# First tiles of two experts taken into the last routing steps of a fused attention and mixture-of-experts layer

**Trace summary.** One profiled execution on the slowest core, in us unless ns is written; L12 is line 12 of the kernel. 1 busy time (PEld: TensorE's weight loads), 2 busy tenths in 40 slices (PEclk: granted clock), 3 DMA queues, 4 the chain that ended last, 5 costly groups with the idle time before them and its releaser, 6 DMA issues.

```text
span 375.5 us, 9705 instructions
## 1 busy us (share of the span) xinstructions
PE 328.7 (88%) x3384; PEld 306.9 (82%) x3385; DVE 269.1 (72%) x713; ACT 193.5 (52%) x375; POOL 129.8 (35%) x169
## 2 busy tenths in 40 slices
PE   7398888988972289999999999999999999999990
PEld 7366777767752279999999999999999999999990
DVE  3626788988665148878887889879798888885560
ACT  2479897778912023664346533664356523663340
POOL 2431257455466400334213332333124431333213
PEclk9779999999996579999999999999999999999996
DMA  6998345164122247235639347284229422333112
GB/s 182 309 292 254 90 165 177 52 214 169 58 86 85 87 102 236 28 58 147 191 44 286 62 110 227 28 246 105 42 28 266 99 42 39 60 56 53 35 24 28
DMA packets 35028, 45.63 MB, mean 122 GB/s; under 512 B 3136, under 2 KB 30784, under 8 KB 34880
## 3 DMA queue, kind: packets, MB, share of 16 engines
q1 hardware_dynamic: 24184, 30.30, 27.6%
q0 software_dynamic: 7088, 9.51, 14.3%
q10 hardware_dynamic: 3735, 5.55, 4.7%
HBM read 29.49 MB, written 15.86 MB: 121 GB/s over the span
## 4 chain that ended last, share of the span: by engine, by line
PE 72%; DVE 9%; POOL 7%; issue 6%; DMA 3%; ACT 2%; SPq 0%; POOLq 0%; DVEq 0%
PE bank L1026 29%; PE bank L1039 19%; PE bank L1045 10%; PE bank L862 4%; POOL slot_rows L338 4%; PE bank L887 3%; PE bank L935 2%; PE bank L905 2%; POOL rstd L323 2%; PE bank L914 2%; DVE bn L532 1%; DMA x_all<-x 1%; DVE x_all L584 1%; ACT probs L443 1%; PE bank L957 1%
## 5 line engine op out<-in xcount | busy, mean ns | idle before, releaser
L516 ACT ACTIVATE hid_parts<-bank,b_in_now 128x256 fp32r<-128x256 f32 x152 | 66.3, 508 | 124.7 <-PE bank L1026 124.7
L398 POOL DMA_INDIRECT out<-y_sb,dest_i x38 | 68.9, 1814 | 173.2 <-DVE y_sb L840 167.4
L1026 PE MATMUL bank<-xs_t,w_in_sb 128*128 128x256 f32 x912 | 112.1, 282 | 3.2 <-issue 3.0
L1026 PEld LDWEIGHTS bank<-xs_t,w_in_sb 128*128 128x128 f32 x912 | 109.4, 189 | 4.9 <-issue 4.3
L1039 PE MATMUL bank<-w_out_sb,hid_parts 128*128 128x256 f32 x608 | 76.7, 283 | 0.0
L1039 PEld LDWEIGHTS bank<-w_out_sb,hid_parts 128*128 128x128 f32 x608 | 73.3, 189 | 0.0
L516 ACT ACTIVATE hid<-bank,b_in_now 128x256 f32<-128x256 f32 x152 | 66.9, 520 | 0.0
L811 DVE TENSOR_TENSOR hid_parts<-hid,hid_parts 128x512 fp32r<-128x512 f32 x76 | 51.9, 685 | 10.9 <-ACT hid L516 10.7
L1045 PE MATMUL bank<-w_out_sb,hid_parts 128*128 128x256 f32 x304 | 39.0, 281 | 0.0
L1045 PEld LDWEIGHTS bank<-w_out_sb,hid_parts 128*128 128x128 f32 x304 | 37.3, 188 | 0.0
L443 ACT ACTIVATE probs<-bank,scal 120x2048 f32<-120x2048 f32 x16 | 31.4, 1964 | 10.1 <-PE bank L887 10.1
(11 more groups left out here) (119 smaller groups left out, 371.2 us busy)
## 6 DMA issues: line engine op xcount, KB each, us to landing
w_in_raw<-w_in SPq DMA_DIRECT2D x6, 1024.0 KB, 5.9
w_out_raw<-w_out SPq DMA_DIRECT2D x6, 1024.0 KB, 9.5
xs<-slot_rows SPq DMA_DIRECT2D x20, 260.0 KB
slot_rows<-pad SPq DMA_DIRECT2D x16, 260.0 KB, 5.8
out<-x_all SPq DMA_DIRECT2D x8, 256.0 KB, 3.4
w_in_raw<-w_in ACTq DMA_DIRECT2D x2, 1024.0 KB, 5.4
w_out_raw<-w_out ACTq DMA_DIRECT2D x2, 1024.0 KB, 7.9
keys_raw<-keys_dram SPq DMA_DIRECT2D x8, 240.0 KB, 10.7
```

What stands on the lines that cost most here:

```text
L398: pool.indirect_dma_start(out=out, out_offset=bass.IndirectOffsetOnAxis(ap=dest_i[:, s:s + 1], axis=0), in_=y_sb[:, s, :], in_offset=None, ...
L516: ins = act.activation(out[:, m + k, :], HB[m // 2][:, k * SLOT:(k + 1) * SLOT], ACT.Gelu, bias=b_in_now[i][:, m + k:m + k + 1])
L1026: ins = pe.matmul(HB[m // 2][:, (m % 2) * SLOT:(m % 2 + 1) * SLOT], w_in_sb[i][:, w_part, c, m * P:(m + 1) * P], xs_t[:, x_part, c, :], st ...
```

**Starting point.**

| | us |
|---|---|
| median of three runs | 379.09 |
| lowest, highest | 376.65, 379.96 |
| the profiled execution's own time | 377.35 |
| its span in the profile | 375.5 |
| TensorE matmul busy | 328.7 (88%) |
| VectorE busy | 269.1 (72%) |
| ScalarE busy | 193.5 (52%) |
| GpSimd busy | 129.8 (35%) |

**Task.**

```python
h = layernorm(x)                                   # x: (8, 256, 256)
q, k, v = 16 heads of h, ctx, ctx                  # ctx: (8, 120, 256), 16 wide each
logits = tanh(einsum(q, k) * scale / sqrt(16)) * exp(log_C)
attn = softmax(where(mask, -inf, logits))
x = x + tanh(g_xattn[0]) * (heads(attn @ v) @ W_out.T)

t = layernorm(x)
top_w, top_idx = top_k(t @ W_gate, 2)              # 2 of 8 experts for each of 2048 tokens
combine = scatter(softmax(top_w), top_idx)
for e in range(8):
    y = gelu(t @ W_in[e] + b_in[e]) @ W_out[e] + b_out[e]    # 256 -> 1024 -> 256
    out = out + combine[..., e, None] * y
x = x + tanh(g_ffn[0]) * out
```

**Patch.** Experts 0 and 1 get a first tile of their own. After five of the eight batches are routed, the next free slot of both experts is raised to the start of their second tile if it is below it (a maximum), so that the first tile's contents are fixed; its unused slots hold padding written at the start. SyncE loads tile 0 (expert 0) once the sends of five batches have landed, and tile 1 (expert 1) after it. The last batch's steps on TensorE, ScalarE and VectorE are written out with the products, Gelus and subtractions of those two tiles between them. The weights of expert 1 are split before its first tile, the high parts by ScalarE. The plan then counts tiles from 2 on; expert 0 needs at least one more tile and the others at least two. The per-expert loops of TensorE are unrolled over the eight experts; VectorE's pairs shift by one. The matmuls that only kept TensorE running before the first tile go. The exponential of the gate gap is e to the power of the gap on GpSimd where it was an exponential on ScalarE.

```diff
     NPAIR = E // 2
-    CAP = TOK + SLOT
+    CAP = TOK + 2 * SLOT
+    EARLY = 2
+    CLOSED = B - 3
...
+        def rank_bank(b):
+            return AT if b < LATE else bank[:, 6 + b - LATE, :]
         def gate_bank(b):
...
+            return rank_bank(b)[:, 0:ST * E].rearrange("p (s e) -> p s e", s=ST)
...
             sp.wait_ge(pad_done, 2 + SS)
-            for e in range(E):
-                sp.dma_start(slots_view[e, 1], pad[:, :, :]).then_inc(second_out, 16)
-            for b in range(B):
+            for e in range(EARLY):
+                sp.dma_start(slots_view[e, 0], pad[:, :, :]).then_inc(front_out, 16)
+            for e in range(1, E):
+                sp.dma_start(slots_view[e, 2], pad[:, :, :]).then_inc(second_out, 16)
+            def base_rows(b):
...
+            for b in range(B - 2):
+                base_rows(b)
+            for i in range(2):
+                sp.wait_ge(sent[i], 16 * TOPK * ST * ((CLOSED + 1 - i) // 2))
+            sp.wait_ge(klo_done, B // 2)
+            sp.wait_ge(xs_free, 1)
+            sp.dma_start(xs[:, :, :], slots_view[0, 0]).then_inc(xs_in, 16)
+            base_rows(B - 2)
+            sp.wait_ge(xs_free, 2)
+            sp.dma_start(xs[:, :, :], slots_view[1, 0]).then_inc(xs_in, 16)
+            base_rows(B - 1)
+            sp.wait_ge(w_split, 1)
+            sp.dma_start(w_in_raw[0][:, :, :], w_in_view[2]).then_inc(w_in_in[0], 16)
+            sp.dma_start(w_out_raw[0][:, :, :], w_out_view[2]).then_inc(w_out_in[0], 16)
...
                     sp.wait_ge(xs_free, first + t + 1)
-                    sp.dma_start(xs[:, :, :], slots_view[e, t]).then_inc(xs_in, 16)
+                    sp.dma_start(xs[:, :, :], slots_view[e, t + 1]).then_inc(xs_in, 16)
...
-            with sp.Fori(0, NPAIR - 1) as i:
+            slots_then(0, 0, weights=False)
+            load_slots(1)
+            end_with_pad(sp, 2, pad_out)
+            sp.wait_ge(next_low, 2 * DC)
+            sp.dma_start(w_in_raw[1][:, :, :], w_in_view[3]).then_inc(w_in_in[1], 16)
+            sp.dma_start(w_out_raw[1][:, :, :], w_out_view[3]).then_inc(w_out_in[1], 16)
+            with sp.Fori(1, NPAIR - 1) as i:
...
+            def choice(b):
+                pool.wait_ge(gap_done, b + 1)
+                pool.tensor_tensor(egap[:, :], euler[:, :], gap[:, :], ALU.pow).then_inc(egap_done, 1)
...
+                pool.wait_ge(egap_done, b + 1)
...
             def step(b):
+                if 0 <= b - 2:
+                    choice(b - 2)
...
             iota = dict(base=0, allow_small_or_imprecise_dtypes=True)
-            pool.iota(base[:, 0, :], [[CAP, E]], channel_multiplier=0, **iota)
-            pool.iota(first_row[:, :], [[CAP, E]], channel_multiplier=0, **iota)
+            free = dict(iota, base=SLOT)
+            pool.iota(base[:, 0, 0:EARLY], [[CAP, EARLY]], channel_multiplier=0, **iota)
+            pool.iota(base[:, 0, EARLY:E], [[CAP, E - EARLY]], channel_multiplier=0, **dict(iota, base=EARLY * CAP + SLOT))
+            pool.iota(first_row[:, :], [[CAP, E]], channel_multiplier=0, **free)
+            pool.memset(least[:, 0:1], 1.0)
+            pool.memset(least[:, 1:E], float(LEAST))
...
                            ).then_inc(y_sent, 16)
+            pool.wait_ge(front_out, 16 * EARLY)
             step(2)
-            pool.wait_ge(second_out, 16 * E)
+            pool.wait_ge(second_out, 16 * (E - 1))
...
-            pool.wait_ge(plan_done, 1)
...
                 for s in range(SS):
-                    after = value(pool, t * SS + (s + 2))
-                    pool.wait_ge(plan_done, 1)
-                    pool.wait_ge(y_sb_done, after)
+                    if later(t, EARLY):
+                        after = value(pool, t * SS + (s + 2))
+                        pool.wait_ge(plan_done, 1)
+                        pool.wait_ge(y_sb_done, after)
+                    else:
+                        pool.wait_ge(y_sb_done, t * SS + (s + 2))
...
+            for t in range(EARLY):
+                results(t)
+            pool.wait_ge(plan_done, 1)
...
-            def choice(b):
-                act.wait_ge(gap_done, b + 1)
-                if b >= 1:
-                    act.wait_ge(pay_done, b)
-                act.activation(egap[:, :], gap[:, :], ACT.Exp).then_inc(egap_done, 1)
...
                     bounded(b, 1)
-                if 0 <= b - 2:
-                    choice(b - 2)
...
             act.dma_start(w_out_raw[1][:, :, :], w_out_view[1]).then_inc(w_out_in[1], 16)
-            for b in range(6, B + 2):
+            for b in range(6, B):
...
+            act.wait_ge(av_done, 2 * B)
+            act.wait_ge(w_in_in[1], 16)
+            act.activation(w_in_sb[1][:, 0, :, :], w_in_raw[1][:, :, :], ACT.Copy).then_inc(next_high, 1)
+            xn2_turned(B - 2)
+            act.wait_ge(w_out_in[1], 16)
+            act.activation(w_out_sb[1][:, 0, :, :], w_out_raw[1][:, :, :], ACT.Copy).then_inc(next_high, 1)
+            act.activation(warm[:, :], scal2[:, 0:1], ACT.Gelu)
+            def gelus(i, t, pairs):
+                for m in pairs:
+                    act.wait_ge(h_done, t * HP + (m + 1))
+                    for out, done in ((hid_parts[:, 0], gelu_high), (hid, gelu_full)):
+                        for k in range(2):
+                            ins = act.activation(out[:, 2 * m + k, :], HB[m][:, k * SLOT:(k + 1) * SLOT],
+                                                 ACT.Gelu, bias=b_in_now[i][:, 2 * m + k:2 * m + k + 1])
+                        ins.then_inc(done, 1)
+            act.wait_ge(b_in_done, EARLY)
+            gelus(0, 0, (0,))
+            xn2_turned(B - 1)
+            gelus(0, 0, (1, 2, 3))
+            gelus(1, 1, range(HP))
...
                 with act.Fori(first, end) as t:
-                    for m in range(0, FC, 2):
...
+                    gelus(i, t, range(HP))
             act.wait_ge(plan_done, 1)
-            act.activation(warm[:, :], scal2[:, 0:1], ACT.Gelu)
...
                 dve.wait_ge(rank_done, after)
+                if b == CLOSED:
+                    dve.wait_ge(closed, 1)
...
                 dve.tensor_copy(slot_i[i][:, :, :], slot_f[:, :, :]).then_inc(slots_done, 1)
+                if after == CLOSED:
+                    dve.wait_ge(rank_read, after)
+                    dve.tensor_tensor(base[:, 0, 0:EARLY], base[:, 0, 0:EARLY], first_row[:, 0:EARLY], ALU.max
+                                      ).then_inc(closed, 1)
...
                 if b == 7:
+                    dve.wait_ge(bias_in, 32)
+                    for e in range(EARLY):
+                        b_in_of(e, e)
...
                 raw, high, low = half_of_w_in(i, c)
-                dve.wait_ge(w_in_high, t + 2)
+                dve.wait_ge(hid_low, t * HP + 1)
...
                 raw, high, low = half_of_w_out(i, c)
-                dve.wait_ge(w_out_high, t + 2)
+                dve.wait_ge(hid_low, t * HP + 2)
...
                     slots(b - 2)
+                if b == B - 1:
+                    invert(b)
...
             dve.wait_ge(consts_done, 1)
-            for b in range(2, B + 2):
+            for b in range(2, B):
...
-            dve.wait_ge(rank_read, B)
...
-            link(dve.tensor_scalar(n_tiles[:, :], n_tiles[:, :], float(LEAST), None, ALU.max))
...
-            link(dve.tensor_tensor(start[:, :], n_scan[:, :], n_tiles[:, :], ALU.subtract))
...
+            def make_plan():
+                dve.wait_ge(rank_read, B)
...
+                link(dve.tensor_tensor(n_tiles[:, :], n_tiles[:, :], least[:, :], ALU.max))
+                link(dve.tensor_tensor_scan(n_scan[:, :], ones[:, 0:E], n_tiles[:, :], float(EARLY), ALU.mult, ALU.add))
...
                 dve.wait_ge(tx_done, t + 1)
-                turned_x = XT.rearrange("p (c q) -> p c q", c=DC)
+                turned_x = (XT if later(t, 1) else HB[HP - 1]).rearrange("p (c q) -> p c q", c=DC)
...
+            def low(m, t):
+                dve.wait_ge(gelu_full, t * HP + (m + 1))
+                dve.tensor_tensor(hid_parts[:, 1, 2 * m:2 * m + 2, :], hid[:, 2 * m:2 * m + 2, :],
+                                  hid_parts[:, 0, 2 * m:2 * m + 2, :], ALU.subtract).then_inc(hid_low, 1)
+            def rows_out(e, t, splits=False):
+                dve.wait_ge(meta_step, 5 * t + 5)
+                for s in range(SS):
+                    ins = dve.tensor_scalar(b_wgt[:, s, :], b_out_sb[:, bass.ds(e, 1), :].squeeze(1),
+                                            wgt[:, s:s + 1], None, ALU.mult)
+                ins.then_inc(b_wgt_done, 1)
+                dve.wait_ge(y_sent, t * (16 * SS) + 16)
+                ins = dve.tensor_copy(dest_i[:, :], dest_f[:, :])
+                if not splits:
+                    ins.then_inc(w_split, 1)
+                dve.wait_ge(b_wgt_done, t + 1)
+                for s in range(SS):
+                    dve.wait_ge(y_done, t * SS + (s + 1))
```

(217 more changed lines are left out.)

27 lines of the change are left out of this document (2 added, 25 removed).

**Effect.** The edit saved 6.0% of the run time.

The changed kernel takes 355.38 us (median of four runs, 354.99 to 357.05) against 378.61 us for the kernel before (four runs, 376.65 to 379.96). The ratio is 0.940, interval 0.9367 to 0.9434: 23.2 us less. The direction was forecast; the time lies 2.6 us under the low end of the range.

What follows compares the result with a forecast made beforehand. No throughput bound in the routing gap, TensorE back to back after it: from 105.5 us, 9 us steps, 24 us tiles, 4 to 5 us waits, 1 to 2 us low clock; third tile 16 us earlier, so 363 us, range 358 to 369.5.

Steps and rivals of the forecast that it cites:

- No tile is added: Expert tiles: closing two first tiles after five batches adds no tile; expert 1 has at least 513 rows, expert 0 two tiles.
- The way to the other side: Expert tiles: bad row splits give both experts one more padded tile, 2 times 12.2 us, 387 us; slower by over 1%: 0.03.
- The third tile near 144.5 us: TensorE after the two early tiles: the third tile starts near 144.5 us instead of 160.61 us, 16 us less.
- the short routing steps: TensorE after the attention: turns, spread, projection, gates and ranks take some 9 us.
- 4 to 5 us of waits: TensorE between attention and third tile: projection and gates wait on VectorE's chain, tile 0's second product on the last ranks.
- the low clock: TensorE between attention and third tile: products that start at the low clock add 1 to 2 us.
- a start at 105.5 us: End of the attention: tile 0's rows can be loaded then, so TensorE has work from about 105.5 us on.
- The unrolled loops should move under 1 us: TensorE's per-expert loops: unrolling them should change the time by under 1 us.
- The power should move under 1 us: Gate gap exponential, done as a power on GpSimd: should change the time by under 1 us.
- The rows of tile 2 are there in time: Load of the third tile: its rows are sent by about 130 us, in time for its start.

**Why the forecast had the direction and missed the range.**

**What caused the gain.** 23.2 us were won. The main cause is that TensorE computes the first tiles of two experts while GpSimd sends the last batch's rows and these land: 11.2 of the 23.2 us. With the tiles held back until all rows had landed, the kernel took 371.5 us; let run directly behind the last ranks, 360.3 us; taken between the last batch's routing steps as well, 355.4 us. Where the tiles were held back, TensorE stood still for 10.73 us waiting for the sends. The parts, each from one kernel to the next; in another order they could come out somewhat differently:

| Kernel | us | step |
|---|---|---|
| before, runs beside the experiments | 378.2 | |
| with TensorE's expert loops unrolled | 374.8 | -3.4 |
| with two tiles closed and loaded early, weights early, power on GpSimd, tiles behind the landed sends | 371.5 | -3.3 |
| tiles directly behind the last ranks | 360.3 | -11.2 |
| tiles between the routing steps too (the change) | 355.4 | -4.9 |

**No tile is added: right.** The forecast held that closing two first tiles early pads no further tile. The tiles keep 912 matmuls of the first product in both profiles, so 19 tiles of 48. Closing two first tiles after five batches cost no padded tile. The way to the other side, two padded tiles for 24 us, did not occur.

**The third tile near 144.5 us: 2.8 us too late.** It started at 141.67 us, 18.9 us earlier than the 160.61 us before. The forecast added 33 us of work (9 for the short routing steps, 24 for the tiles), 4 to 5 us of waits and 1 to 2 us for the low clock to a start at 105.5 us. Measured from the profile after: the last values product ends at 104.71 us, 0.8 us sooner; TensorE idled 4.45 us in 104 to 142 us, as forecast; its busy time from 104.71 to 141.67 us is 33.55 less 0.7 and 0.3 at the window's edges, 32.5 us, slow products included, where 34.5 had been allowed. About 25.6 us of it are tile work, which is the 24 and the low clock's share. The short steps, put at 9 us, are the term that was too large: about 7 us are left for them. The 0.8 us need no cause in the change. Five kernels that are alike up to there start that last product anywhere from 103.6 to 104.4 us, and at 26 us the runs were already 0.6 us apart.

A shorter sum would have come out better. The second product of tile 0 needs the last ranks, which the forecast itself put at about 123.5 us. What is left of the two tiles behind their first product is 24.5 - 6.3 = 18.2 us by the rows before, which gives 141.7 us. The second product did start at 124.14 us, released by VectorE's read of those ranks. In the kernel with only the loops rolled up again, tile 0's first product ran at full clock, TensorE waited 2.96 us there instead of 1.48, and the second product started at 124.35 us, no earlier. So waits and slow products ahead of that point take each other's place, and adding both up is not the path that ends last.

**"The unrolled loops should move under 1 us": this step failed.** Unrolling TensorE's loops over the experts, put alone into the kernel before, won 3.4 us; rolling them up again in the changed kernel cost 4.8 us in the median, and 4.27 us between the third tile and the last in the profile. The measured time is 7.6 us under the 363 us of the forecast. Of these, 3.6 us are the loops, 2.8 us the earlier third tile, and 0.5 us the kernel before, whose median was 378.6 us beside the changed kernel and 379.1 us in the forecast; 0.7 us are not placed. With 3.4 us for the loops the low end of the range would have been 354.6 us and the 355.4 us inside it; with only the short steps put right (2.0 us) it would have been 356.0 us and still too high. With the loops in pairs TensorE stood idle before the first product of each expert from the second on, with nothing to wait for: 0.24 to 0.66 us seven times, 3.0 us in the page of the kernel before ("issue"). The larger idle times are at each jump back of the pair loop. From slot turn to slot turn it is 12.80 us over such a jump and 11.73 within an expert, so slightly more than the idle time goes. This row was on the page before the forecast. A kernel that is bound by TensorE back to back pays such idle time in full, and the forecast did not ask what the unrolling would do with it. The starts in the middle of the loop's body have two reads of the plan and no jump of the pair loop, and show 0.24 to 0.26 us; those behind its jump show 0.65 or 0.66. So about 0.4 us go with the jump. The Trainium skill, page "Advanced Engine Details and Errata", section "Control Flow Timing", gives about 0.05 us for a jump and 0.11 us for a compare with a jump. These rows show more, and no run separates the jump itself from fetching the body again.

**The low clock.** Before, TensorE ran 1.36 of 10 us from 120 to 130 us at a granted clock of 0.50, 1.2 GHz. After, that stretch has 0.83 to 1.00, and the mean of 104 to 142 us is 0.96. The allowance of 1 to 2 us was close in size: of tile 0's first product, 12 matmuls took 2.84 us where 1.7 us is the time at full clock, and the next six 1.28 instead of 0.97. The low clock is no part of the 11.2 us: held back behind the sends, the 48 matmuls of tile 0's first product took 7.92 us instead of 5.8, and directly behind the last ranks they took 8.28, since TensorE had been mostly idle before them there too.

**"The power should move under 1 us": about right, with the other sign.** Alone in the kernel before it made the time 1.0 us longer (ratio 1.003, 1.0012 to 1.0048). It does not take part in the gain. In the changed kernel VectorE waits 3.8 us for the last power, which stands behind four sends, and TensorE 1.5 us behind it. Putting it two sends earlier took 1.1 us off TensorE's wait and won nothing: 359.0 us in the median of four runs, with one of them at 355.7. In the slowest of them, which was profiled, the payload and sends of the last batch ran into VectorE's long subtractions, the next load came 3.6 us later, and TensorE waited 4.36 us for the third tile. A GpSimd operation of 0.30 us took 1.34 us there. The Trainium skill, page "SBUF — State Buffer", section "SBUF: two separate sides", says that VectorE with two SBUF inputs and a GpSimd operation that reads SBUF exclude each other for a whole instruction. This trace agrees with that for the small operation: it ran from 124.03 to 125.37 us, inside VectorE's three subtractions of 123.99 to 125.88 us, and took four times its usual time. The two copies behind it ended at 125.93 and 127.07 us, each 0.05 us after the end of a subtraction (125.88 and 127.02 us). For the indirect send of 3.40 us, beside two subtractions of 2.34 us together, no run tells that exclusion from another cause: in the changed kernel a send from 125.43 to 126.52 us, beside subtractions from 125.94 us on, took its usual 1.09 us.

**"The rows of tile 2 are there in time": right, and closer than it looked.** The forecast had these rows sent by about 130 us. In the changed kernel the last send ended at 131.07 us, the load was issued at 135.12 and the turn came at 139.34 without a wait. With the last power two sends earlier, the sends ended 4.0 us later, and the turn came 3.2 us after the load's issue (138.76 to 141.98 us) and a wait of 4.36 us. By these 3.2 us the changed kernel has about 1 us to spare, an estimate.

**What to carry to other kernels.**

When a data-dependent phase ends in a long chain of sends, landing, load and turn, fix a piece of the next phase early enough that the bound engine can work on it through that chain: here the wait for the sends carried 11.2 us of 23.2, and weaving the same work between the last short steps another 4.9. To forecast when the bound engine is through, go from the wait that ends last (here the last ranks) and add only the work behind it. In a phase that is back to back on one engine, read the idle time released by "issue" at loop starts: it is paid in full, and a change of the loop's form is a term of its own in the forecast. Before an operation is moved earlier, look at what its followers will then run beside: in the profiled execution here, the engine that feeds the next load was slowed by more than the wait that was removed.

**What the runs showed of the hardware.**

- With loops in pairs and two plan reads for each expert, TensorE idled 0.24 to 0.38 us at an expert's start in the middle of the body and 0.65 to 0.85 us behind the jump back (0.51 us where the loop is entered after other tiles); in unrolled code with one read at a constant place, 0.0.
- A GpSimd operation on 128x2 values that took 0.30 us otherwise took 1.34 us beside VectorE's subtractions of 128x512. Indirect sends of routed rows took 0.96 to 1.61 us, and one took 3.40 us beside subtractions of 128x1024.
- After 10.73 us of idle time 48 matmuls took 7.92 us, at a granted clock of 0.50 from 130 to 135 us and 0.93 from 135 to 140 us; back to back they take 5.8 us.
